# Half of the experts' results gathered inside the scan stage, and x read from SBUF

### What is the reference?

```python
x = _layernorm(x + _L0_attn_ref(x, ...))
# experts: each token goes to its best expert; the result is weighted with its share
out = y[route_idx, jnp.arange(n)] * route_p[:, None]
x = _layernorm(x + out)
# scan layer: projection, convolution, gates, recurrence over time
_, hs = jax.lax.associative_scan(combine, (deltaA, BX), axis=1)
y = jnp.einsum('bldn,bln->bld', hs, Cm) + Dp * xc
x = _layernorm(x + y * _silu(z) @ W_out.T)
x = _layernorm(x + _L1_ffn_ref(x, ...))
```

### Which lines change?

Eight of the 16 slices are gathered and summed in the expert stage, as before; the other eight move into the scan stage, at fixed slots of the loops of GpSimd and VectorE. Their gathers write into the memory of `hs`, all four units of it. The block of the expert stage no longer copies x to DRAM and waits for none of the late slices; `slot_i` and the shares live on in SBUF. In the scan stage TensorE transposes x out of `x_all`, and the loads of `x_st` from DRAM are gone for all 32 sequences. VectorE, not GpSimd, adds epsilon to the variance, and ScalarE normalizes five of the first eight slices between expert tiles.

```diff
...
+SLICE = 4
+EARLY = 8
...
+    def gather(self, nc, y, q):
+
+        h = 0 if q * SLICE < PART_T[0] else 1
+        for k in range(SLICE):
+            t = q * SLICE + k
+            nc.gpsimd.indirect_dma_start(out=y[:, k], out_offset=None, in_=self.out_dram[h],
+                                         in_offset=bass.IndirectOffsetOnAxis(ap=self.slot_i[:, t:t + 1], axis=0)
+                                         ).then_inc(self.gathered[q % 8], 16)
+
+    def sums(self, nc, dve, y, x, q, stats, mv, steps=range(4)):
+
+        for step in steps:
+            if step == 0:
+                dve.wait_ge(self.gathered[q % 8], 16 * SLICE * (q // 8 + 1))
+                nc.vector.tensor_tensor(y, y, self.share[:, q * SLICE:(q + 1) * SLICE].unsqueeze(2).to_broadcast([P, SLICE, D]),
+                                        ALU.mult).then_inc(self.summed, 1)
+            if step == 1:
+                dve.wait_ge(self.summed, 2 * q + 1)
+                nc.vector.tensor_tensor(x, x, y, ALU.add).then_inc(self.summed, 1)
+            if step == 2:
+                dve.wait_ge(self.summed, 2 * q + 2)
+                for k in range(SLICE):
+                    last = nc.vector.bn_stats(stats[:, k], x[:, k])
+                last.then_inc(self.stat_ok, 1)
+            if step == 3:
+                dve.wait_ge(self.stat_ok, 2 * q + 1)
+                for k in range(SLICE):
+                    last = nc.vector.bn_aggr(mv[:, k], stats[:, k])
+                last.then_inc(self.stat_ok, 1)
+                dve.wait_ge(self.stat_ok, 2 * q + 2)
+                nc.vector.tensor_scalar_add(mv[:, :, 1], mv[:, :, 1], EPS).then_inc(self.e_var_ok, 1)
+
+    def inverse_deviation(self, nc, pool, mv, rstd, half, q):
+
+        pool.wait_ge(self.e_var_ok, q + 1)
+        nc.gpsimd.tensor_tensor(rstd, mv[:, :, 1], half, ALU.pow).then_inc(self.e_rstd_ok, 1)
...
-        y_all = sb("y_all", [P, NT, D])
-        stats = sb("stats_e", [P, NT, 6])
-        mv = sb("mv_e", [P, NT, 2])
-        rstd = sb("rstd_e", [P, 2, NT])
-        shift = sb("shift_e", [P, NT])
-        cst = sb("cst_e", [P, 2, NT])
+        y_all = sb("y_all", [P, EARLY * SLICE, D])
...
-                for q in range(SLICES):
-                    if q < EARLY:
-                        sp.wait_ge(norm_a, q + 1)
-                    else:
-                        sp.wait_ge(norm_v, q - EARLY + 1)
-                    sp.dma_start(x2_dram[q * SLICE * P:(q + 1) * SLICE * P, :].rearrange("(t p) d -> p t d", p=P),
-                                 x1_all[:, columns(q), :]).then_inc(x2_out, 16)
-                sp.wait_ge(x2_out, 16 * SLICES)
...
                 pool.wait_ge(y_out, 16 * GROUPS_0)
                 for q in range(EARLY):
-                    gather(q)
-                    if q >= 4:
-                        inverse_deviation(q - 4)
-                for q in range(EARLY - 4, EARLY - 2):
-                    inverse_deviation(q)
-                pool.wait_ge(y_out, 16 * GROUPS)
-                for q in range(EARLY, SLICES):
-                    gather(q)
-                    inverse_deviation(q - 2)
-                for q in range(SLICES - 2, SLICES):
-                    inverse_deviation(q)
+                    routing.gather(nc, y_all[:, columns(q)], q)
+                    if q == 3:
+                        pool.wait_ge(e_consts, 1)
+                    if q >= 3:
+                        routing.inverse_deviation(nc, pool, mv[:, columns(q - 3)], rstd[:, columns(q - 3)], half[:], q - 3)
+                for q in range(EARLY - 3, EARLY):
+                    routing.inverse_deviation(nc, pool, mv[:, columns(q)], rstd[:, columns(q)], half[:], q)
...
+                    if i >= FIRST_SUM + 11 and (i - FIRST_SUM - 11) % 3 == 0:
+                        normalize((i - FIRST_SUM - 11) // 3)
+                for q in range(EARLY - 3, EARLY):
                     normalize(q)
...
-                SUMMED = (SLOT_TILES - FIRST_SUM) // 3
-                for q in range(SUMMED, SLICES):
-                    sums(q)
-                    if q < EARLY:
-                        shifts(q - 3)
-                        if q == EARLY - 1:
-                            shifts(q - 2)
-                    elif q - 2 < EARLY:
-                        shifts(q - 2)
-                    else:
-                        normalize(q - 2)
-                for q in range(SLICES - 2, SLICES):
-                    normalize(q)
+                for q in range(EARLY - 3, EARLY):
+                    shifts(q)
...
-        x_st = sb("x_st_s", [P, 2, TPB, D])
...
+        LATE = NT // SLICE - EARLY
+        late_y = hs[:].rearrange("p b j t -> p (b j t)").rearrange("p (q k d) -> p q k d", q=LATE, k=SLICE)
...
-                def load(q):
-                    after(sp, xt_ps, q - 1)
-                    after(sp, x_in, 16 * q)
-                    sp.dma_start(x_st[:, q % 2], x2_dram[q * L:(q + 1) * L, :].rearrange("(t p) d -> p t d", p=P)).then_inc(x_in, 16)
...
-                for q in range(2):
-                    load(q)
                 for s in range(FIRST, ALL):
-                    if (q := due(s, -19)) is not None and q + 2 < ROUNDS:
-                        load(q + 2)
...
+                def late_results(k):
+                    if k == 0:
+                        pool.wait_ge(routing.y_out, 16 * (SLOT_TILES // RG))
+                    routing.gather(nc, late_y[:, k], EARLY + k)
+
+                def late_deviation(k):
+                    routing.inverse_deviation(nc, pool, late_mv[:, k], late_rstd[:, k], half[:], EARLY + k)
+
+                GATHERED = {-20: (0, 1), -18: (2,), -17: (3,), -4: (4, 5, 6), -3: (7,)}
+                DEVIATED = {-17: (0,), -16: (1,), -8: (2,), -5: (3,), -4: (4,), -3: (5,), -1: (6,), 1: (7,)}
+
                 for s in range(FIRST, LAST + 8):
+                    for k in GATHERED.get(s, ()):
+                        late_results(k)
+                    for k in DEVIATED.get(s, ()):
+                        late_deviation(k)
...
+                def late_sums(k):
+
+                    q = EARLY + k
+                    x = x_all[:, q * SLICE:(q + 1) * SLICE]
+                    routing.sums(nc, dve, late_y[:, k], x, q, late_stats[:, k], late_mv[:, k])
+
+                def late_rows(k):
+
+                    q = EARLY + k
+                    x = x_all[:, q * SLICE:(q + 1) * SLICE]
+                    dve.wait_ge(routing.e_rstd_ok, q + 1)
+                    for t in range(SLICE):
+                        last = nc.vector.tensor_scalar(x[:, t], x[:, t], late_mv[:, k, t, 0:1], late_rstd[:, k, t:t + 1], ALU.subtract, ALU.mult)
+                    last.then_inc(routing.rows_ok, 1)
+
+                SUMMED = {-16: (0, 1, 2), -9: (3,), -4: (4,), -3: (5,), -1: (6,), 1: (7,)}
+                NORMED = {-9: (0, 1), -8: (2,), -2: (3,), 2: (4,), 3: (5,), 4: (6,), 5: (7,)}
...
+                    for k in SUMMED.get(s, ()):
+                        late_sums(k)
+                    for k in NORMED.get(s, ()):
+                        late_rows(k)
...
                 def turn_x(q):
-                    pe.wait_ge(x_in, 16 * (q + 1))
+                    after(pe, routing.rows_ok, q * TPB // SLICE + 1 - EARLY)
                     after(pe, dbc_ok, q)
                     for t in range(TPB):
-                        last = nc.tensor.transpose(ps_a[:, 0, t * P:(t + 1) * P], x_st[:, q % 2, t], ident[:])
+                        last = nc.tensor.transpose(ps_a[:, 0, t * P:(t + 1) * P], x_all[:, q * TPB + t], ident[:])
                     last.then_inc(xt_ps, 1)
...
```

More of the change, by code:

```diff
@@ L50, with __init__ @@
 PART_SEQS = tuple(t // TPB for t in PART_T)
+SLICE = 4
+EARLY = 8
 COUNTED, COUNTS_IN, SLOTTED, NAMED, ROUTE_OPS = 7, 8, 19, 22, 22
 class Routing:
-    def __init__(self, nc, memory):
+    def __init__(self, nc, memory, slot_i, share):
         sb = lambda name, shape, dt=FP32: memory.enter_context(nc.sbuf_tensor(name, shape, dt))
@@ L84, in __init__ @@
         self.slot_f = sb("slot_f", [P, NT])
-        self.slot_i = sb("slot_i", [P, NT], U32)
+        self.slot_i, self.share = slot_i, share
         self.past = [self.marked[0:1].rearrange("o t e -> o (t e)")[:, 0:PART_TILES[h] * E].rearrange("o (t e) -> o t e", e=E) for h in range(PARTS)]
@@ L93, in __init__ @@
         self.scattered = [sem(f"scattered{h}") for h in range(PARTS)]
+        self.out_dram = [nc.dram_tensor(f"outputs_by_expert{h}", [PART_TILES[h] * P, D], FP32).ap() for h in range(PARTS)]
+        self.y_out, self.summed, self.stat_ok, self.e_var_ok, self.e_rstd_ok, self.rows_ok = (sem(n) for n in
+            ("y_out", "summed", "stat_ok", "e_var_ok", "e_rstd_ok", "rows_ok"))
+        self.gathered = [sem(f"gathered{k}") for k in range(8)]
     def constants(self, nc, pool):
@@ L826, with experts @@
 WPACK = M + MC * D + MC + D
-SLICE = 4
-def experts(nc, x1_all, routing, w_all, x2_dram):
+def experts(nc, x1_all, routing, w_all):
     with ExitStack() as memory:
@@ L836, in experts @@
```

(62 more changed lines are left out.)

### Where does the old version spend its time?

The page is one execution under the profiler, slowest core; times in us unless marked ns, Lnnn a source line. Parts: engine busy times, 40 slices in busy tenths (PEclk is TensorE's granted clock), DMA queues, the critical chain, the costliest instruction groups (busy, mean ns, idle before and its releaser), DMA issues. The chain is left out here.

```text
span 2631.6 us, 62810 instructions
## 1 busy us (share of the span) xinstructions
PE 2183.8 (83%) x22913; PEld 1490.6 (57%) x22913; DVE 2032.5 (77%) x4698; ACT 1846.1 (70%) x5105; POOL 1592.4 (61%) x1234
## 2 busy tenths in 40 slices
PE   6999999999999999799247778778877887557776
PEld 4666666666666666599235555545555554335554
DVE  4777777777778777577528888888888988789995
ACT  4877777777777777565348889889888989413232
POOL 3444444444443555245817888888888888847775
PEclk9999999999999999899668999998999998867778
DMA  3011111111100111233358888898888898300000
GB/s 89 18 22 22 22 23 22 22 22 22 22 19 12 27 26 25 93 93 93 100 116 166 161 168 160 169 174 163 170 162 171 162 174 168 73 0 17 12 17 21
DMA packets 308853, 211.87 MB, mean 81 GB/s; under 512 B 89633, under 2 KB 303170, under 8 KB 308546
## 3 DMA queue, kind: packets, MB, share of 16 engines
q1 hardware_dynamic: 304450, 199.45, 37.0%
q0 software_dynamic: 4096, 8.40, 1.0%
HBM read 171.58 MB, written 36.18 MB: 79 GB/s over the span
## 5 line engine op out<-in xcount | busy, mean ns | idle before, releaser
L1286 POOL TENSOR_TENSOR hs<-hs,c_rep 128x1024 f32<-128x1024 f32 x256 | 601.7, 2368 | 100.3 <-DVE hs L1481 100.1
L1481 DVE TENSOR_TENSOR_SCAN hs<-decay,ps_bx 128x1024 f32<-128x1024 f32 x256 | 580.5, 2275 | 44.0 <-PE ps_bx L1602 29.0
L475 ACT ACTIVATE probs<-neg_s,neg_max 128x256 f32<-128x256 f32 x1024 | 511.9, 502 | 68.0 <-DVE neg_max L566 67.5
L1409 ACT ACTIVATE decay<-rep,a_sb 128x255 f32<-128x255 f32 x1024 | 431.7, 498 | 112.4 <-DMA rep<-d_dram 105.7
L566 DVE CUSTOM_DVE_ANT_0 neg_s<-clipped,ps_rel 128x256 f32<-128x256 f32 x1024 | 369.0, 417 | 170.3 <-DVE clipped L555 139.9
L1602 PE MATMUL ps_bx<-ident_s,w_bx 128*128 128x128 f32 x2048 | 291.6, 289 | 188.2 <-ACT w_bx L1398 129.8
L483 ACT COPY probsT<-ps_T 128x512 f32<-128x512 f32 x512 | 294.9, 576 | 165.4 <-PE ps_T L728 165.4
L1602 PEld LDWEIGHTS ps_bx<-ident_s,w_bx 128*128 128x128 f32 x2048 | 247.3, 149 | 237.0 <-ACT w_bx L1398 142.4
L555 DVE TENSOR_SCALAR clipped<-ps_qk 128x1024 f32<-128x1024 f32 x256 | 312.1, 1219 | 89.8 <-PE ps_qk L704 84.4
L704 PE MATMUL ps_qk<-kT,arena 64*128 64x256 f32 x2048 | 293.8, 406 | 5.5 <-DVE clipped L555 3.5
L715 PE MATMUL ps_rel<-rel_sb,arena 64*32 64x256 f32 x8192 | 282.1, 384 | 5.9 <-POOL arena L379 5.9
(11 more groups left out here) (250 smaller groups left out, 3842.6 us busy)
## 6 DMA issues: line engine op xcount, KB each, us to landing
rep<-d_dram SPq DMA_DIRECT2D x512, 256.0 KB, 7.8
q_c<-q_dram SPq DMA_DIRECT2D x512, 8.0 KB
d_dram<-delta SPq DMA_DIRECT2D x32, 256.0 KB, 4.7
rows_by_expert<-cum SPq DMA_DIRECT2D x20, 256.0 KB, 2.3
rows<-rows_by_expert SPq DMA_DIRECT2D x20, 256.0 KB, 2.8
outputs_by_expert<-y_st SPq DMA_DIRECT2D x20, 256.0 KB
arena<-in_moe_packed_w SPq DMA_DIRECT2D x1, 4624.0 KB, 15.0
x_st<-in_attn_x SPq DMA_DIRECT2D x32, 128.0 KB, 2.1
```

Source lines behind the costliest of these rows:

```text
L475: last = nc.scalar.activation(probs[:, u % 2, n], neg_s[:, u % 2, n], ACT.Exp, scale=-1.0, bias=neg_max[:, u % 2, n:n + 1], accum_out=row_ ...
L1286: nc.gpsimd.tensor_tensor(hs[:, g % HB], hs[:, g % HB], c_rep[:, q % 3].unsqueeze(1).to_broadcast([P, CT, L]), ALU.mult).then_inc(prod_ok, 1)
L1409: last = nc.scalar.activation(decay[:, g % 4, j, 1:], rep[:, h, 4 * j + ks, 1:], ACT.Exp, scale=a_sb[:, 2, at:at + 1])
L1481: nc.vector.tensor_tensor_scan(hs[:, g % HB].rearrange("p j t -> p (j t)"), decay[:, g % 4].rearrange("p j t -> p (j t)"), ps_bx[:, g % 2] ...
```

### How long did it take before?

| | before |
|---|---|
| median time | 2626.47 us |
| profiled execution: time, span | 2633.36 us, 2631.6 us |
| mean granted TensorE clock | 0.922 of full speed |
| PE / DVE / ACT / POOL busy | 83% / 77% / 70% / 61% |
| hardware DMA queue | 199.45 MB, 37.0% of 16 engines |
| software DMA queue (indirect) | 8.40 MB, 1.0% |

### Did it help?

Run time went down by 1.6%.

| | before | after |
|---|---|---|
| median of the runs | 2625.51 us (2621.19 to 2627.05, 4 runs) | 2582.9 us (2578.73 to 2585.81, 4 runs) |
| ratio, 95% interval | | 0.9839 (0.9821 to 0.9858) |
| profiled execution: span, clock | 2631.6 us, 0.922 | 2584.1 us, 0.929 |
| hardware DMA queue | 199.45 MB | 191.06 MB |

The change takes 42.6 us, 1.6%.

The account below looks back on a forecast made before the run. The prediction took 55 us without TensorE work between the stages to be on the path, and SyncE's queue to bound the scan rounds. It summed 2626.5 - 46 + 5 - 9 = 2576 us, range 2561 to 2594 us.

Parts of the forecast that it names:

- The stretch between the last expert tile and the scan stage: Before the scan stage: 55 us without TensorE work come off the path, all but 9 us, a gain of 46 us.
- the scan's fill: Before the first scan: late gathers ahead of GpSimd's second `u` make it some 10 us late, the first scan 4 to 6.
- a loss of 5 us: Scan stage: the first scan's delay of 4 to 6 us is partly regained in later slots, leaving 5 us lost.
- The rounds: Scan stage, 32 rounds: SyncE no longer issues the load of x ahead of `c_rep`; 0.3 us a round, 9 us gained.
- The way to the other side: Scan's first units wait for gathers queued behind `rep` transfers, 50 us in all, ending at 2631 us; slower given 0.03.

### Why was the prediction right in sum and wrong in one step?

The forecast was 2576 us with a range of 2561 to 2594 us; measured were 2582.9 us against 2625.5 us before. The main cause of the gain is that the gathers, sums and normalizing of the late half of the experts' results no longer lie alone between two stages. The trace of before has 55 us between the last expert tile and the first load of the scan stage, with GpSimd issuing one gather every 1.25 us or more, and without one matrix multiplication. With x read from SBUF alone, and all gathers left in the expert stage, the kernel took 2618.66 us (0.9970 of before, 0.9957 to 0.9982); the whole change is at 0.9839. So some 8 us come from x in SBUF, and some 34 us from the moved gathers with the changes in the expert stage that go with them.

Step by step:

- The stretch between the last expert tile and the scan stage was to shrink from 55 us to 9 us, a gain of 46 us. The direction was right and the term too small: the scan stage starts 55.1 us earlier. Of the 9 us that were missed, 4 lie in what is left behind the last expert tile (5.1 us, not 9), and 5 in the expert stage itself, whose last tile ends 4.8 us earlier. The 5.1 us are 4.7 us of normalizing and hardly anything for the end of the block. In the kernel before that end took 5.9 us from VectorE's last operation, because the DRAIN with which GpSimd closes the block ended 7.3 us after GpSimd's last operation, at 1324.5 us; after the change its DRAIN (5.7 us) ended a microsecond before ScalarE was done. What sets the length of a DRAIN was not tried. In the expert stage VectorE had waited 6.9 us for GpSimd's deviations; after the change it waits for none. From the 41st expert tile to the last it took 82.0 us with the old order of the work, in two kernels, and 77.5 us with the new one, in four. Which of the edits did this (one operation less a slice on GpSimd, or its place one slice nearer) was not tried.
- In the scan's fill the late gathers were to stand ahead of GpSimd's second `u` (the product of `delta` and the convolved x), which was to be 10 us late, and the first scan 4 to 6 us. They were 11.2 and 5.9 us late. This reading of the program order held.
- "Part of this is regained in later slots, as the first states only fill the pipeline: a loss of 5 us." This is the step that failed: the loss was taken to shrink behind the first scan, and it grew. It was 6 us at the first scan and 22 us at scan 6, and 18 us were left at scan 24. The diff puts the normalizing of the last four slices on VectorE ahead of scans 3 to 6, and the prediction gave it no price. It costs 14.5 us where 4.4 would do when GpSimd is quiet. With these four slices moved to slots 40 to 136 the kernel took 2575.0 us, with the four on ScalarE in the same slots 2575.29 us: both 9 us less than the change by their ratios (0.9805 and 0.9807 beside 0.9839). From the first scan to scan 6 the first of these runs took 20.6 us instead of 33.5 us, and of these 12.9 us 7.8 were left at the last scan. So the rest of the pipeline gives back only about a third of what the first round loses.
- Why it costs so much: an operation of VectorE with one scalar pair, from SBUF to SBUF, stood still while GpSimd ran a multiplication, and ended just behind it. In quiet stretches it takes 0.32 to 0.34 us, in these up to 2.39 us, and GpSimd's multiplication takes 2.37 us. The scans of VectorE, which read one operand from PSUM, kept their 2.27 us throughout, and ScalarE's operations on the same rows kept 0.49 us. The Trainium skill states a rule for this, in "SBUF — State Buffer", section "Who interferes with whom": VectorE and GpSimd share one pair of ports, the one that issues first holds it for a whole instruction, and the other waits fully; `tensor_scalar` is among the operations that can run in VectorE's two-port modes, which take the pair. Beside GpSimd's multiplications the traces agree: a block lasts to the end of the one that runs (1.93 us beside one of 1.89 us, 2.39 us beside one of 2.38 us), not a share of it. Beside GpSimd's inverse deviations (128x4 elements, 1.04 us) they do not: of twelve normalizing operations in 3.13 us, four started during one, and each took 0.34 us as in a quiet stretch. There the measurement decides.
- The rounds were to gain 0.3 us each, 9 us in all, by the load of x from DRAM that SyncE no longer issues ahead of the copies that the loop waits for. They gained 0.40 us each in the trace, and 0.30 to 0.42 us over all four kernels without the load. With the loads put back alone, their data unused, the 28 rounds from scan 24 to 248 took 795.1 us again instead of 786.7 us. In the time of the whole kernel that run showed only 4 us by the ratios (0.9855, 0.9839 to 0.9872, beside 0.9839), while x from SBUF alone showed 8.6 us; so the size of this term is known only to some 4 to 12 us. Whether the issue, the 128 KB or TensorE's wait for the load cost it stays open.
- The way to the other side, gathers that queue behind the replication of delta, exists but is small: the last 16 gathers, which ran beside the replication, landed after a median of 8.5 us, the first 16 after 2.8 us, and VectorE waited 8.7 us for slice 4 of the late ones. It had that time: before, it was idle for 14.6 us at this place.

In the traces the misses are 9 us of gain too little for the stage start, 13 us of loss too little for the first rounds (18 us at scan 24, forecast 5 us) and 2 us of gain too little for the rounds, so they nearly cancel. That the sum came within 7 us of the measured time is in part luck. The 7 us between forecast and measured time also hold what the traces do not settle: the two profiled executions are 47.5 us apart, the medians 42.6 us.

### What carries over to other kernels?

Work that fills a gap between stages is worth moving under the next stage's fill, and each piece of it needs a price at the place where it lands, beside what the other engines do there: the same four operations cost 1.1 us in a quiet stretch and 2.3 to 6.8 us beside a busy GpSimd. What stands in the program order ahead of the first units of a pipeline should be only what they need; work with a deadline far off, as the last four slices of four tiles here (first read for sequence 24, some 20 rounds later), goes to an engine that is not blocked, or to a slot in the steady part. And when a stage seems bounded by a queue, look at everything that is issued ahead of the transfer that the loop waits for.

### What did the runs show of the hardware that was not expected?

- An operation of VectorE of 0.33 us grew to 2.39 us when GpSimd started a multiplication of 2.38 us beside it (slice 7 in the run with the rows moved), and four of them took 6.81 us beside four GpSimd operations in a row. Beside GpSimd's operations on 128x4 elements the same operation kept 0.34 us.
- Removing the DRAM copy of x behind the last normalizing did not bring the next stage nearer: from VectorE's last operation of the one stage to its first of the other it is idle for 5.93 us with the copy and without it. The block waited for GpSimd's DRAIN, which ended 7.3 us after GpSimd's last operation in both. In all six kernels it ended 13.1 to 13.4 us after the block's last gather had been issued; whether the gathers set that was not tried.
- Gathers by indirect DMA landed after 2.5 us (median) between the stages and after 2.8 us early in the fill. Later in the fill, where the replication of delta kept the DMA engines busy, they landed after 8.5 us (7.3 to 8.9).
